# Loading W_fc beside the attention, transposing on TensorE and running block 0's projection three groups per tile

## The edit

Ahead of block 0: W_v goes to QF's place, W_o to LT's place and the last four tiles of W_fc's buffer. W_v's loads and seven of W_fc's chunks (1, 3, ... 13) are issued on ScalarE's queue, the others on SyncE's as before; only chunks 14 and 15 still wait for W_o's use. The rows' statistics are taken for two tiles of x at a time. ScalarE takes the mean of |W_fc| of chunks 0 to 5 before the layernorm of block 0, and of the rest after it (VectorE takes one tile of each of the last five chunks). Block 0's eight transposes by DMA become 64 matmuls against a float16 identity, which ScalarE and VectorE copy from PSUM to LT.
Block 0's fc: S1 and S2 are added up on GpSimd; W_proj's mean is taken half on ScalarE and half on VectorE over hidden tiles 1 to 25 (before: three quarters on ScalarE, tiles 1 to 22), and its second reading starts at hidden tile 29 instead of 27.
Block 0's proj: three groups of tokens are run for each W_proj tile, the third into the PSUM that fc used; the bias rows and the fourth group come after. VectorE does block 1's layernorm ahead of the epilogues of block 0.
Epilogues of later groups add the two terms that don't need the matmul first, and the last group is done in two halves.

```diff
+        WO1 = at("WO1", [128, 4, D], F32, big + 114688)
+        WV = at("WV", [128, 8, D], F32, wv_at)
+        WO0 = at("WO0", [128, 4, D], F32, wo_at)
...
 def _(sync):
+                WO, h = (WO0, k) if k < 2 else (WO1, k - 2)
+                sync.dma_start(out=WO[:, 2 * h:2 * h + 2, :], ...).then_inc(d_wo[k], 16)
             for k in range(16):
-                if k >= 8:
-                    sync.wait_ge(v_wa, 2 * (k - 8) + 2)
+                if k % 2 == 1 and k < 14:
+                    continue
+                if k >= 14:
+                    sync.wait_ge(v_wa, 2 * (k - 14) + 14)
                 sync.dma_start(out=WF[:, 2 * k:2 * k + 2, :], ...).then_inc(d_wf[k], 16)
-            for gr in range(4):
-                transposes(gr)
...
 def _(gpsimd):
+            for j in range(NJ):
+                gpsimd.wait_ge(a_gelu, j + 1)
+                if j == 0:
+                    gpsimd.tensor_copy(out=S1[:], in_=GT[j % 2][:]).then_inc(g_s1, 1)
+                else:
+                    gpsimd.wait_ge(g_s1, j)
+                    gpsimd.tensor_tensor(out=S1[:], in0=S1[:], in1=GT[j % 2][:], op=OP.add).then_inc(g_s1, 1)
+                gpsimd.wait_ge(a_sq, j + 1)
+                if j == 0:
+                    gpsimd.tensor_copy(out=S2[:], in_=GSQ[:]).then_inc(g_s2, 1)
+                else:
+                    gpsimd.wait_ge(g_s2, j)
+                    gpsimd.tensor_tensor(out=S2[:], in0=S2[:], in1=GSQ[:], op=OP.add).then_inc(g_s2, 1)
...
 def _(scalar):
+            for q in range(8):
+                k = 2 * (q % 2)
+                scalar.wait_ge(v_rc1, q + 1)
+                scalar.activation(out=r1[:, k:k + 2], in_=rc1[:, k:k + 2], func=AF.Sqrt).then_inc(a_r1, 1)
+                if 2 <= q < 6:
+                    scalar.dma_start(out=WV[:, 2 * (q - 2):2 * (q - 2) + 2, :], ...).then_inc(d_wv[q - 2], 16)
+            for k in range(1, 14, 2):
+                scalar.dma_start(out=WF[:, 2 * k:2 * k + 2, :], ...).then_inc(d_wf[k], 16)
+            for k in range(K_ABS):
+                abs_f(k)
...
+            hi_0(0)
+            hi_0(1)
+            evict_hi(0)
...
+            for k in range(K_ABS, 16):
+                abs_f(k)
...
                     if c >= 2:
                         scalar.wait_ge(v_g, c - 1)
+                        if c < 34:
+                            scalar.wait_ge(g_s1, min(c - 1, 32))
                     scalar.activation(out=GT[c % 2][:], in_=F[j % 4], func=AF.Gelu, ...)
-                    if c >= 1:
-                        scalar.wait_ge(v_s2, c)
+                    if 1 <= c <= NJ:
+                        scalar.wait_ge(g_s2, c)
...
 def _(tensor):
+            for g in range(4):
+                for sp in range(2):
+                    for h in range(2):
+                        u = 4 * g + 2 * sp + h
...
+                        for c in range(4):
+                            d = 4 * h + c
+                            last = tensor.matmul(out=F[u % 3][:, 128 * c:128 * c + 128],
+                                                 lhsT=HL(g)[:, sp, 128 * d:128 * d + 128], rhs=ident16[:],
+                                                 start=True, stop=True, skip_group_check=True)
+                        last.then_inc(p_tr, 1)
...
+                    O = [P[0], P[1], FB[:, 0:1024]]
+                    tensor.wait_ge(v_tp, 1)
+                    for j in range(NJ):
+                        tensor.wait_ge(v_g, j + 1)
+                        tensor.wait_ge(v_qp, j + 1)
...
+                        for tg in range(3):
+                            for s in range(2):
+                                for hh in range(2):
+                                    last = tensor.matmul(out=O[tg][:, 512 * hh:512 * hh + 512], ...)
...
+                    tensor.wait_ge(v_rc3, 1)
...
+                    tensor.wait_ge(v_pf, 1)
...
 def _(vector):
-            ln2(0)
+            ln2_l(0)
+            ln2_lo(0)
+            ln2_lo(1)
+            evict_lo(0)
...
-                    stats(0)
-                    epilogue(0)
-                    ln2(1)
+                    stats(0)
+                    ln2(1)
+                    first(0, P[0])
+                    first(1, P[1])
...
```

More of the change, by code:

```diff
@@ L35, in scan_tiles, with scan_on_act @@
     return list(range(32 * (j - SCAN0) // n, 32 * (j - SCAN0 + 1) // n))
[L36 to L40, removed]
+def scan_on_act(t):
+    return t % 2 == 1
+J_GP = 27
+J_QP = 29
 N_QP0 = NJ - J_QP
 LA = 4
+K_V = 11
+K_ABS = 6
 def build_nc():
@@ L133, in build_nc @@
         d_ring = [sem(f"d_ring{k}") for k in range(4)]
-        d_wa = [sem(f"d_wa{k}") for k in range(8)]
+        d_wv = [sem(f"d_wv{k}") for k in range(4)]
+        d_wo = [sem(f"d_wo{k}") for k in range(4)]
         d_wf = [sem(f"d_wf{k}") for k in range(16)]
@@ L211, in _ @@
                 else:
[L212 to L216, removed]
+                    scanned(t - 4)
                 r = 16 + t
@@ L220, in _ @@
                 if u < 4:
[L221 to L225, removed]
+                    scanned(28 + u)
                 else:
@@ L264, in _ @@
                 gpsimd.dma_start(out=XE[gr][:], in_=xg[gr, :, :]).then_inc(d_xe[gr], 16)
-            for gr in range(32):
-                gpsimd.wait_ge(v_out, gr + 1)
+            for gr in range(31):
+                if gr < 3:
+                    gpsimd.wait_ge(v_rest, gr + 1)
+                else:
+                    gpsimd.wait_ge(v_pf, gr + 1)
                 gpsimd.dma_start(out=og[gr, :, :], in_=XE[gr % 2][:]).then_inc(d_out[gr % 2], 16)
@@ L270, in _ @@
                     gpsimd.dma_start(out=XE[gr % 2][:], in_=xg[gr + 2, :, :]).then_inc(d_xe[gr % 2], 16)
-            for k in range(2):
-                gpsimd.wait_ge(d_out[k], 16 * 16)
+            for hh in range(2):
+                gpsimd.wait_ge(v_pf, 32 + hh)
+                gpsimd.dma_start(out=og[31, :, 512 * hh:512 * hh + 512],
+                                 in_=XE[1][:, 512 * hh:512 * hh + 512]).then_inc(d_out[1], 16)
+            gpsimd.wait_ge(d_out[0], 16 * 16)
+            gpsimd.wait_ge(d_out[1], 16 * 17)
         @block.scalar
@@ L303, in stats, with abs_f @@
                 scalar.activation(out=r3, in_=rc3, func=AF.Sqrt).then_inc(a_r3, 1)
-            scalar.preload_act_table(AF.Sqrt)
[L306 to L311, removed]
-            ln2(0)
[L313 to L318, removed]
+            def abs_f(k):
+                scalar.wait_ge(d_wf[k], 16)
+                for j in range(2 * k, 2 * k + 2):
+                    if j % 2 == 0 and k >= K_V:
+                        continue
+                    n = j if k < K_V else K_V + k
+                    if n >= 2:
+                        scalar.wait_ge(a_scf, n - 1)
+                    scalar.activation(out=P[n % 2], in_=WF[:, j, :], func=AF.Abs,
+                                      accum_out=pscan[:, j:j + 1]).then_inc(a_scf, 1)
@@ L319, in _ @@
+            hi_0(3)
+            evict_hi(2)
+            evict_hi(3)
+            for k in range(K_ABS, 16):
+                abs_f(k)
             scalar.preload_act_table(AF.Gelu)
@@ L342, in _ @@
                             scalar.wait_ge(s, v)
-                            k = sum(not scan_on_dve(y) for y in range(t))
+                            k = t // 2
                             if k >= 2:
@@ L385, in spread, with sums @@
                 last.then_inc(signal, 1)
+            def sums(b):
+                last = None
+                for q in range(4):
+                    for k, S in enumerate((S1, S2)):
+                        last = tensor.matmul(out=F[2][:, 2 * q + k:2 * q + k + 1],
+                                             lhsT=S[:, 128 * q:128 * q + 128], rhs=one,
+                                             start=True, stop=True, skip_group_check=True)
+                last.then_inc(p_stat, 1)
             ones = one.to_broadcast([128, 128])
@@ L397, in _ @@
                                   start=(n == 0), stop=(n == 15), skip_group_check=True)
-                tensor.matmul(out=F[2][:, 0:2], lhsT=rb, rhs=mv1[:, 2 * (n % 2):2 * (n % 2) + 2],
+                tensor.matmul(out=F[2][:, 0:2], lhsT=rb, rhs=mv1[:, 2 * m:2 * m + 2],
                               start=(n == 0), stop=(n == 15), skip_group_check=True).then_inc(p_sv, 1)
@@ L403, in _ @@
             spread(acol, FB[:, 0:1024], p_ab)
+            tensor.wait_ge(v_i16, 1)
+            tensor.wait_ge(v_att, 1)
+            for g in range(4):
+                for sp in range(2):
+                    for h in range(2):
+                        u = 4 * g + 2 * sp + h
+                        if h == 0 and sp == 0:
+                            tensor.wait_ge(a_hi, g + 1)
+                        if h == 0 and sp == 1:
+                            tensor.wait_ge(v_lo, g + 1)
+                        if u >= 3:
+                            w = u - 3
+                            if w // 2 % 2 == 0:
```

(130 more changed lines are left out.)

188 lines of the change are left out of this document (115 added, 73 removed).

## The computation

```python
# x: (8, 2048, 1024) = 16 sequences over 8 cores; one head, so softmax over axis=1 of size 1 is 1
x = x + attn(layernorm(x), w_qkv, w_o)      # all weights of the "softmax" are 1: the same row for
                                            # every token, o = W_o @ (W_v @ sum_s layernorm(x)_s)
def absmean(W):                             # ternary weights
    gamma = mean(abs(W)) + 1e-6
    Ws = W / gamma
    return sign(Ws) * minimum(round(abs(Ws)), 1.0)
h = einsum('btd,hd->bth', layernorm(x), absmean(W_fc))     # d = 1024, h = 4096
h = layernorm(gelu(h), ln_w, ln_b)
x = x + einsum('bth,dh->btd', h, absmean(W_proj))
```

## Baseline

| what | value |
|---|---|
| time, median of 3 runs | 2034.24 us (2034.03 to 2034.37) |
| the profiled execution: its time, and its span on the slowest core | 2036.68 us, 2035.1 us |
| busy share of the span: PE, DVE, ACT, POOL | 92%, 57%, 25%, 2% |
| first fc matmul of block 0 starts; last piece of block 0's proj ends (chain of waits) | 153.75 us; 457.64 us |
| DMA from 90 to 120 us; from 30 to 65 us | 342 GB/s; 268 GB/s |
| one operation on DVE in block 0's fc: S1 add, S2 add, G high, G low | 684, 684, 480, 751 ns |
| one on DVE there: W_fc to ternary, mean of a W_proj tile | 1278, 1211 ns |
| one on ACT there: GELU, square, W_fc's sign, mean of a W_proj tile (and its read) | 578, 631, 1134, 1011 (187) ns |
| one abs-mean of a W_fc tile on ACT ahead of block 0, start to start | 1.04 us |
| last proj matmul ends; its three VectorE steps end; span ends | 2022.0; 2026.1; 2035.1 us |

### One profiled run, no edit

The page is one execution under the profiler, slowest core; times in us unless marked ns, Lnnn a source line. Parts: engine busy times, 40 slices in busy tenths (PEclk is TensorE's granted clock), DMA queues, the critical chain, the costliest instruction groups (busy, mean ns, idle before and its releaser), DMA issues.

```text
span 2035.1 us, 23614 instructions; the slowest of 8 cores (2022.5 to 2035.1 us)
## 1 busy us (share of the span) xinstructions
PE 1878.5 (92%) x8562; PEld 857.9 (42%) x8562; DVE 1150.8 (57%) x1735; ACT 503.0 (25%) x757; POOL 34.4 (2%) x68
## 2 busy tenths in 40 slices
PE   6109876999999999999999999999999999999997
PEld 3104322344444444444444444444444444444443
DVE  6749984517767677527751577137730776147411
ACT  0047853103312332003310232013310332023200
POOL 0000000000000000000000000000000000000000
PEclk9559988899999999999999999999999999999999
DMA  6973556230035200820041001310041002100010
GB/s 182 337 226 135 184 167 197 47 98 22 1 71 178 83 1 9 229 84 11 1 104 42 21 1 29 96 42 1 1 104 42 21 1 57 37 32 1 1 42 21
DMA packets 101986, 150.52 MB, mean 74 GB/s; under 512 B 71536, under 2 KB 71664, under 8 KB 99824
## 3 DMA queue, kind: packets, MB, share of 16 engines
q1 hardware_dynamic: 92656, 115.46, 19.9%
q0 software_dynamic: 9216, 33.56, 4.7%
HBM read 115.44 MB, written 16.78 MB: 65 GB/s over the span
## 4 chain that ended last, share of the span: by engine, by line
PE 84%; DVE 5%; DVEq 3%; DMA 2%; issue 2%; ACT 1%; SPq 1%; ACTq 0%; POOL 0%; POOLq 0%
PE PB L448 42%; PE FB L426 38%; DVEq L710 2%; DMA XR<-wp 2%; SPq L203 1%; PE FB L396 1%; DVE S L707 1%; PE FB L467 1%; PE FB L460 1%; DVE S L702 1%; DVE QP L553 1%; DVE small L680 1%; ACT GSQ L336 1%; PE FB L382 1%; DVE QF L548 0%
## 5 line engine op out<-in xcount | busy, mean ns | idle before, releaser
L448 PE MATMUL PB<-QP,G 128*128 128x512 fp8e4 x4096 | 902.5, 382 | 25.6 <-DVE QP L553 25.6
L426 PE MATMUL FB<-LT,QF 128*128 128x512 f16 x4096 | 891.3, 380 | 5.4 <-DVE QF L548 5.4
L448 PEld LDWEIGHTS PB<-QP,G 128*128 128x128 f16 x4096 | 401.6, 99 | 522.9 <-issue 53.1
L426 PEld LDWEIGHTS FB<-LT,QF 128*128 128x128 fp8e4 x4096 | 401.6, 98 | 493.3 <-issue 14.4
L331 ACT ACTIVATE GT<-FB 128x512 f32<-128x512 f32 x256 | 152.3, 595 | 957.9 <-PE FB L426 525.9
L585 DVE SCALAR_TENSOR_TENSOR XE<-PB,small,XE 128x1024 f32<-128x1024 f32 x32 | 41.1, 1283 | 428.1 <-PE PB L448 425.9
L702 DVE TENSOR_TENSOR S<-S,GT 128x512 f32<-128x512 f32 x248 | 171.4, 691 | 178.3 <-ACT GT L331 178.3
L711 DVE SCALAR_TENSOR_TENSOR G<-GT,lnw_c,G 128x512 f16<-128x512 f32 x256 | 192.4, 752 | 19.9 <-issue 0.9
L707 DVE TENSOR_TENSOR S<-S,GSQ 128x512 f32<-128x512 f32 x248 | 171.4, 691 | 7.0 <-issue 0.4
L336 ACT ACTIVATE GSQ<-GT 128x512 f32<-128x512 f32 x256 | 161.6, 631 | 46.8 <-DVE S L707 25.3
L708 DVE TENSOR_SCALAR G<-GT,lnw_c 128x512 f16<-128x512 f32 x256 | 122.8, 480 | 0.0
(11 more groups left out here) (107 smaller groups left out, 519.1 us busy)
## 6 DMA issues: line engine op xcount, KB each, us to landing
XR<-wp SPq DMA_DIRECT2D x64, 512.0 KB, 4.9
XR<-x SPq DMA_DIRECT2D x60, 512.0 KB, 5.2
WF<-wf SPq DMA_DIRECT2D x16, 1024.0 KB, 31.8
XE<-x POOLq DMA_DIRECT2D x32, 512.0 KB, 3.8
out<-XE POOLq DMA_DIRECT2D x32, 512.0 KB, 3.0
WA<-wv SPq DMA_DIRECT2D x4, 1024.0 KB, 12.9
WA<-wo SPq DMA_DIRECT2D x4, 1024.0 KB, 21.4
XR<-wv SPq DMA_DIRECT2D x8, 512.0 KB, 7.0
```

What stands on the lines that cost most here:

```text
L426: last = tensor.matmul(out=F[j % 4], lhsT=QF[:, j, 128 * d:128 * d + 128], rhs=LT[:, s, d, :], start=(d == 0 and s == 0), stop=(d == 7 and ...
L448: last = tensor.matmul(out=P[tg % 2][:, 512 * hh:512 * hh + 512], lhsT=G[:, j, s, 128 * tg:128 * tg + 128], rhs=QP[:, j, 512 * hh:512 * hh ...
```

## On the chip

The kernel now needs 1.5% less time.

The changed kernel takes 2003.32 us (median of 4 runs) where the kernel before took 2034.3: the ratio is 0.9845, with a 95% interval of 0.9828 to 0.9862. The profiled execution took 2001.86 us; its span on the slowest core is 2000.3 us, before 2035.1. Times here are medians over all runs of a kernel; some runs were disturbed, which the ratios leave out, so a ratio can differ a little from the quotient of two medians.

What follows compares the result with a forecast made beforehand. TensorE was taken to set the pace from 458 us on, the change acting on what lies ahead. Savings of 19 (start) + 3 (fc) + 25 (proj) + 3 (end) = 50 us gave 1984 us, range 1960 to 2008.

Steps and rivals of the forecast that it cites:

- The proj, forecast 25 us: Block 0's proj: three groups per W_proj tile bring it to about 147 us instead of 173, counted as 25 saved.
- 15 us waiting for block 1's layernorm: Block 0's proj: TensorE waits 15 us for block 1's layernorm, part of the about 147 us.
- 85 us for the pass and 47 for the bias rows and the fourth group: Block 0's proj: one three-group pass takes about 85 us, bias rows and fourth group 47 more.
- The price of 2.25 us for a ternary tile: Block 0's proj: each W_proj tile takes 2.25 us of loading, against 2.6 us of matmuls.
- The fc, forecast 3 us saved: Block 0's fc: moving S1 and S2 from VectorE to GpSimd saves 3 us of 130.
- I count only 3 of the 15 us: Block 0's fc: GpSimd's adds are slower and disturb VectorE, so only 3 of 15 us are gained.
- 115 us for an undisturbed fc: Block 0's fc: if GpSimd kept up beside VectorE, fc would fall from 130 to 115 us.
- strongest counter-case: Block 0's fc: GpSimd's 1.4 us adds exclude VectorE's work; fc 195 us, kernel about 2052; chance 4%.
- The start, forecast 19 us saved: Ahead of block 0: without the DMA transposes' wait, the first fc matmul starts 19 us earlier.
- the first fc matmul should start near 135 us: Ahead of block 0: 15 means of 1.04 us remain behind the layernorm; fc starts near 135 instead of 154 us.
- 107 for all but these four: Ahead of block 0: 33.6 MB still have to land, by about 107 us at 342 GB/s.
- The end, forecast 3 us: End of the kernel: the change there saves 3 us.

## Review

### Why the prediction was right and its terms were wrong

The forecast was 1984 us, 1960 to 2008, faster. The time, 2003.32 us against 2034.3 before, is in the range, and that is partly luck, since errors cancel: block 0's proj gained 18 us more than said, fc came out 22 us worse and the start 12 us worse.

**The main cause of the gain** is the order of block 0's proj. Three groups of tokens per W_proj tile give TensorE 2.6 us of matmuls for each tile that has to be loaded and made ternary, and it is busy for 86.7 of the pass's 88 us (before: 36.5 of 58, behind W_proj's loads). With the same matmuls run one group after the other, and nothing else changed, the kernel was no faster than before (ratio 0.9994, 0.9963 to 1.0025; as changed 0.9845), and the proj 165.4 us in place of 133.6. These 31.8 us are about the whole net gain.

**The proj, forecast 25 us, measured 43** (behind VectorE's last piece of G in fc, 285.9 us before and 298.0 after, which is the forecast's border). The mechanism was right, and the term that was mis-sized was "15 us waiting for block 1's layernorm": the wait was nil. The rest of that sum held: 85 us for the pass and 47 for the bias rows and the fourth group were forecast, 87.9 (293.0 to 380.9) and 45.7 (380.9 to 426.6) were measured, with the pass beginning 5 us ahead of that border. W_proj was ternary at 354.9 us, the layernorm that VectorE then does took 28.3 us, to 383.1, and TensorE was busy with the pass and the bias rows until 394.8. The price of 2.25 us for a ternary tile was too high (thirty of them took 56.9 us, 1.9 each), but that did not decide: at 2.25 us from the first on, which began at 288.2, the layernorm would by estimate have ended near 388, still ahead of 394.8. (The forecast also has 147 instead of 173 as 25, where the difference is 26.)

**The fc, forecast 3 us saved, measured 19 lost.** The step that failed is "I count only 3 of the 15 us": it let GpSimd's adds disturb VectorE, but by less than they relieve it. They hold it up by more. In the timeline of a hidden tile VectorE and GpSimd end by turns, 0.47, 1.13, 1.08, 1.13 and 0.55 us apart, 4.4 us in a row, and fc's 145.7 us up to the first proj matmul are 4.55 a tile. In VectorE's rows the three other operations of a hidden tile grew from 480 + 1278 + 751 to 856 + 1873 + 1387 ns, by 1607 ns, while the two adds taken away were worth 2 x 684 = 1368. Relief was smaller than the harm, and half instead of a quarter of W_proj's means on VectorE added 8 x 1.21 = 10 us more. The runs show the cause: with GpSimd's adds on 8 of 512 columns, which leaves out most of these sums, VectorE's operations were back at 486, 1291 and 758 ns, fc at 114.5 us and the kernel at 1971.67 us; with the sums put back on VectorE the kernel took 1987.68 us, 15.6 less than as changed. So the forecast's 115 us for an undisturbed fc was right. Its strongest counter-case, which put fc at 195 us and the kernel at 2052, had the right mechanism at too high a price: 1.4 us an add and all of VectorE's work excluded. An add takes 1.13 us by that timeline, and the reductions, 1205 ns against 1211 before, are not held up.

The Trainium skill (SBUF — State Buffer, Who interferes with whom) says that a VectorE operation with two SBUF inputs and a GpSimd operation that reads SBUF cannot run together, the later one blocking until the first is done, and that a tensor_reduce is exempt. This case's trace agrees on both counts: 1278 to 1873 ns for the quantization, which has two inputs, 1211 to 1205 for the reduction. G's high half, with one such input, grew as well, from 480 to 856 ns; these two rules do not cover it, and no run here tells why.

**The start, forecast 19 us saved, measured 6.5.** The step that failed is unsaid in "the first fc matmul should start near 135 us": it took over the old time at which the sum over the first sequence's tiles ends, 54 us. It ended at 73, and the first high half of the layernorm (ScalarE) was made at 116.1 us in place of 97.5. What the forecast said of the rest held and more: there is no wait for transposes, fifteen means are left behind the layernorm, 127.3 to 142.8 us, and from the layernorm's first operation to the first fc matmul it is 44.4 us (102.9 to 147.3) in place of 69.4 (84.3 to 153.8). The loads of this stretch, W_proj's first four tiles with them, ended near 130 us, where the forecast had 107 for all but these four, but no mean behind the layernorm waited for them. Two parts of the change moved the 54: taking tiles two at a time (with one at a time, the sum ended at 67 us, fc started at 141.5 and the kernel took 1994.15 us), and W_v's loads beside the tiles (with single tiles the kernel keeps the old pace up to these loads, then the sum falls 13 us behind; with the loads moved behind the tiles it ends at 54 again). Part of the loss on the path is TensorE's clock: the first tile behind each of three waits was summed at a granted 0.50 (1.2 GHz), in 3.75 us in place of 1.95 at 1.00 (2.4 GHz). Moving W_v's loads behind the tiles does not win these 13 us back: W_v then lands up to 37 us after its issue, among 21 MB of W_o and W_fc, fc starts at 157.4 us and the kernel takes 2014.03 us. What the best order would be stays open.

**The end, forecast 3 us, measured 3.8.** From the last proj matmul's end to the span's end it is 9.3 us (1991.0 to 2000.3) in place of 13.1 (2022.0 to 2035.1). One half-width VectorE step is left behind the last matmul instead of three whole ones. This part was not tried alone.

### What to carry to other kernels

Moving elementwise work from a full VectorE to an idle GpSimd was no relief here, 15.6 us worse than leaving it: price such a move as if both ran on one engine, and look whether VectorE's operations got longer. Where a pass waits for its operands, more work per operand is one cure: the same matmuls in another loop order were worth 32 us here, and the layernorm that follows on VectorE fitted beside them without a wait. A stretch that an early part of the path takes is not a constant: loads started beside it and coarser steps in it can give back what is saved behind it.

### What the runs showed of the hardware

Read by their ends, the recorded spans of VectorE and GpSimd contain time in which they stand still: in the changed kernel's fc an operation that took 1278 ns before is shown with 2.29 us, overlapping a GpSimd add that is itself shown with 2.25 us, and the two end 1.13 us apart. That they alternate shows only in their ends.

An engine that issues DMAs can be held by them. With W_v's four loads right ahead of them, ScalarE's seven issues of W_fc chunks took 26.6 us, in which it computed nothing; in the changed kernel, with W_v's loads spread over the tiles of x, the same seven took 3.7 us. The timeline of ScalarE's queue with W_v's loads behind the tiles:

```profile
52.40 2.91 ACTq L362 DMA_DIRECT2D WV<-wv  x4
55.33 26.61 ACTq L366 DMA_DIRECT2D WF<-wf  x7
82.04 1.03 ACT L337 ACTIVATE PB<-WF 128x1024 f32<-128x1024 f32 x1 [29.46 <-issue]
```
